# GNN kernel, fourth stage: first product of an edge batch reordered (one 512-column product, then table products, then the turns of gathered rows)

## The diff under test

The first product of a batch is made in another order, and its waits stand elsewhere. The edge-column product is one of 512 columns, starts the bank, and waits only for the bank; the four table products follow the waits for `OT` and the windows; the four turns, now adding into the bank, follow the wait for the gathered rows. No other function is touched.

```diff
             def first_product(i, b, q, t, par):
-                pe.wait_ge(ot_made, t + 1)
-                pe.wait_ge(gathered[3][b], i * (16 * HALF) + 16 * HALF)
-                pe.wait_ge(q_loaded[b], i * (16 * HALF) + 16 * HALF)
                 if not (type(t) is int and t < 2):
                     pe.wait_ge(h1_ready, t - 1)
-
+                whole = bank(2 + par)
+                mm(whole, EW1[:, 0, :], Gw[b][:, q * BATCH:(q + 1) * BATCH, :], start=True, stop=False)
+                pe.wait_ge(ot_made, t + 1)
+                pe.wait_ge(q_loaded[b], i * (16 * HALF) + 16 * HALF)
                 for j in range(BATCH):
-                    to = bank(2 + par)[:, j * P:(j + 1) * P]
-                    mm(to, G[b][:, q * BATCH + j, :], ident[:], start=True, stop=False, is_transpose=True)
-                    mm(to, EW1[:, 0, :], Gw[b][:, q * BATCH + j, :], start=False, stop=False)
-                    last = mm(to, Win[b][:, q * BATCH + j, :], OT[par][:, j, :], start=False, stop=True)
+                    mm(whole[:, j * P:(j + 1) * P], Win[b][:, q * BATCH + j, :], OT[par][:, j, :], start=False, stop=False)
+                pe.wait_ge(gathered[3][b], i * (16 * HALF) + 16 * HALF)
+                for j in range(BATCH):
+                    last = mm(whole[:, j * P:(j + 1) * P], G[b][:, q * BATCH + j, :], ident[:], start=False,
+                              stop=(j == BATCH - 1), is_transpose=True)
                 last.then_inc(h1_product, 1)
```

## The computation

```python
h_EV = jnp.concatenate([h_E, h_V[src_idx], h_V[tgt_idx]], axis=-1)
h = jax.nn.relu(h_EV @ W1 + b1)
h = jax.nn.relu(h @ W2 + b2)
h_message = h @ W3 + b3
msg_sum = jax.ops.segment_sum(h_message, tgt_idx, num_segments=n)
```

## Baseline

| | before |
|---|---|
| median of 3 runs | 6224.09 us (6220.82 to 6238.45) |
| profiled execution, its own time | 6230.57 us |
| its span | 6228.3 us |
| granted TensorE clock, mean of the span | 0.66 |
| PE / DVE / ACT / POOL busy | 64% / 48% / 17% / 72% |

### Profiler output for the unedited kernel

The page is one execution under the profiler, slowest core; times in us unless marked ns, Lnnn a source line. Parts: engine busy times, 40 slices in busy tenths (PEclk is TensorE's granted clock), DMA queues, the critical chain, the costliest instruction groups (busy, mean ns, idle before and its releaser), DMA issues.

```text
span 6228.3 us, 87926 instructions
## 1 busy us (share of the span) xinstructions
PE 3963.4 (64%) x21107; PEld 3320.2 (53%) x21109; DVE 2970.4 (48%) x6786; ACT 1028.9 (17%) x3122; POOL 4490.6 (72%) x4210
## 2 busy tenths in 40 slices
PE   3343434565656555555568888888866666666664
PEld 3333334565656533333358888888544444444443
DVE  6555556555555555556555555555631111111114
ACT  2222223000000100000021111111322222222222
POOL 7777775777777677777756777776148888888884
PEclk6656556656565655655579999999865555555556
DMA  4111112111111211111134555554035555545554
GB/s 158 53 52 53 53 52 61 52 52 52 52 52 52 65 52 53 53 53 53 53 89 146 152 152 151 151 152 136 12 52 73 70 73 70 73 69 73 69 73 103
DMA packets 553804, 484.84 MB, mean 78 GB/s; under 512 B 101081, under 2 KB 480345, under 8 KB 553762
## 3 DMA queue, kind: packets, MB, share of 16 engines
q0 software_dynamic: 226304, 272.90, 21.7%
q1 hardware_dynamic: 321074, 208.24, 11.3%
q10 hardware_dynamic: 6384, 3.21, 0.2%
HBM read 399.56 MB, written 84.39 MB: 78 GB/s over the span
## 4 chain that ended last, share of the span: by engine, by line
DMA 31%; POOL 23%; PE 22%; issue 16%; DVE 4%; ACT 2%; ACTq 1%; DVEq 1%; another core or an unknown queue 0%; POOLq 0%; SPq 0%
POOL space L535 18%; DMA sums<-R,RX 17%; DMA space<-table,IX 8%; PE ps L1408 8%; POOL sums L589 4%; DMA space<-in_x,IX 4%; PE ps L1558 3%; PE ps L1559 3%; PE ps L1568 2%; PE ps L1577 2%; DMA space<-table_p,IX 2%; PE ps L1557 2%; ACT space L637 2%; DVE acc L1004 1%; PE ps L1545 1%
## 5 line engine op out<-in xcount | busy, mean ns | idle before, releaser
L535 POOL DMA_INDIRECT space<-table,IX x1664 | 1583.9, 952 | 576.1 <-issue 512.9
L1408 PE MATMUL ps<-space 128*128 128x128 f32 x4992 | 1140.7, 421 | 1099.3 <-ACT space L637 563.9
L1408 PEld LDWEIGHTS ps<-space 128*128 128x128 f32 x4992 | 1066.7, 325 | 1167.9 <-issue 877.7
L589 POOL DMA_INDIRECT sums<-R,RX x832 | 1287.7, 1548 | 277.7 <-issue 228.6
L1004 DVE TENSOR_TENSOR acc<-acc,ps 128x128 f32 x2496 | 717.0, 287 | 900.4 <-PE ps L1408 639.6
L535 POOL DMA_INDIRECT space<-table_p,IX x832 | 784.9, 943 | 353.6 <-issue 285.0
L535 POOL DMA_INDIRECT space<-in_x,IX x832 | 789.1, 948 | 258.5 <-issue 252.7
L1657 PE MATMUL ps<-Mw,ET 128*128 128x128 f32 x1664 | 428.3, 438 | 492.9 <-ACT Mw L839 492.9
L1310 DVE TENSOR_TENSOR ET<-ps,srcF 128x512 f32<-128x512 f32 x208 | 143.9, 692 | 1180.4 <-PE ps L1657 1166.0
L1657 PEld LDWEIGHTS ps<-Mw,ET 128*128 128x128 f32 x1664 | 367.9, 326 | 552.9 <-ACT Mw L839 413.5
L615 ACT COPY IX<-srcI 128x8 int32 (+1 forms) x418 | 81.3, 195 | 2717.9 <-DMA space<-table,IX 1977.9
(11 more groups left out here) (201 smaller groups left out, 5665.3 us busy)
## 6 DMA issues: line engine op xcount, KB each, us to landing
space<-in_edge_attr_t SPq DMA_DIRECT2D x104, 512.0 KB
space<-table_q SPq DMA_DIRECT2D x832, 64.0 KB
space<-table_x SPq DMA_DIRECT2D x832, 64.0 KB
space<-table,IX POOLq DMA_INDIRECT x1664, 2.5
space<-in_x,IX POOLq DMA_INDIRECT x832
space<-table_p,IX POOLq DMA_INDIRECT x832
sums<-R,RX POOLq DMA_INDIRECT x832, 3.3
sums<-zeros SPq DMA_DIRECT2D x30, 320.0 KB, 4.7
```

Of the source, the lines that this page charges most:

```text
L535: pool.indirect_dma_start(G[b][:, j, :], None, table, bass.IndirectOffsetOnAxis(ap=IX[b][:, j:j + 1].bitcast(u32), axis=0),).then_inc(gath ...
L589: pool.indirect_dma_start(sums_d[table], bass.IndirectOffsetOnAxis(ap=RX[q % 2][:, j:j + 1].bitcast(u32), axis=0), R[q % 2][:, j, :], None ...
L1408: last = mm(bank(2 * b, 2)[:, j * P:(j + 1) * P], rows[:, j, :], O[b][:, j, :], start=True, stop=True)
```

## On the chip

New time over old: 0.9926, so faster.

The changed kernel takes 6182.44 us (median of 4 runs, 6175.07 to 6184.61) against 6225.22 us: a ratio of 0.9926, 95% interval 0.9908 to 0.9943, 42.8 us less. The forecast was 6184 us, range 6173 to 6212.

The account below looks back on a forecast made before the run. The prediction took POOL's gather issue and PE, coupled through the buffers, to bound the fourth stage. Of at most 46 us from POOL's vanished waits it expected 40, other stages unchanged: likeliest 6184 us, range 6173 to 6212.

Parts of the forecast that it names:

- Two chains nearly level, PE's ring through the buffers and POOL's issue: Fourth stage: POOL issues a half's eight gathers in 9.97 us, PE needs 8.96 us at full clock; buffers couple them.
- No streaming is saved by the wide product: The 512-column edge-column product reads the same columns and weight loads were hidden already, so hardly any streaming goes.
- The product that frees the buffer ends about 7.2 us after the last gather of that half was issued: In each fourth-stage half, PE's buffer-freeing product ends about 1.8 us earlier, because 1.8 us of products run before the landing.
- POOL goes on 0.8 to 1.0 us after that product: POOL can refill the buffer at 8.2 us, inside its 9.97, so waits such as the 1.68 us should vanish.
- The sum: 46 us at most, less about 6 us for stretches at the lower clock level: Fourth stage: 832 gathers x (1.302 - 1.247) = 46 us at most; 40 expected, as lower-clock stretches after idling eat slack.
- The way to slower, a stretch at the lower clock behind each short idle of PE: Idle before the turns costs PE 1.85 us each half: 40 us more, 6264 us; chance of over 0.3% slower 0.07.

## Looking back

### Why the prediction was right

The main cause, shown: PE work that does not need the gathered rows now runs while they are in flight, so PE frees each buffer before POOL wants it, and POOL issues its gathers almost without a break. Over the stage POOL idles 42.6 us less ahead of the same 832 gathers, and the median of the kernel is 42.8 us lower. With the same products and all waits put back in front, the time was that of before (ratio 1.001); with the edge-column product again as four narrow ones but the new order, the gain was whole (0.993). PE's wait for the one-hot tile, which the change moved too, is not the cause: in the kernel before, each batch's tile was ready 3.6 us or more before PE's idle time ended.

- *Two chains nearly level, PE's ring through the buffers and POOL's issue.* Held. POOL needs 9.97 us to issue eight gathers, PE 8.96 us a half at full clock. With seven gathers a half the changed kernel fell to 6080.32 us and the stage to 9.0 us a half, PE's own pace.
- *No streaming is saved by the wide product.* Held: 6178.12 us with four narrow products, and a batch takes 4.48 us in both kernels where PE waits for nothing.
- *The product that frees the buffer ends about 7.2 us after the last gather of that half was issued.* Held: 3903.84 to about 3911.0 in the trace, and 7.3 us in the median half from 3300 to 4200 us, against 9.5 before.
- *POOL goes on 0.8 to 1.0 us after that product, so that its waits for PE vanish.* Held but for every 15th half. There POOL starts 3.85 us after PE has freed the buffer, before the change and after it. 7.4 and 3.85 us are more than POOL's 9.97, and a pause of 1.2 to 1.5 us is left. Gaps of more than 0.8 us between gathers, from 3300 to 4100 us, fell from 21 (34 us beyond the ordinary 0.30) to 4 (4 us), and all four are of this kind.
- *The sum: 46 us at most, less about 6 us for stretches at the lower clock level.* This term had the wrong cause. The stage ran at a granted clock of 1.00 after the change, against 0.97 before, so no slow stretch ate slack. What was not recovered is mainly the pause at every 15th half: 5.0 us from 3300 to 4200 us, about 6 us over the stage by estimate. That the forecast came so near is in this part luck. A gather takes 1.256 us rather than 1.247, 7 us over 832. The size itself cannot be judged finer: 40, 42.8 and 46 us all lie inside the interval (0.9908 to 0.9943 is 57 to 35 us).
- *The way to slower, a stretch at the lower clock behind each short idle of PE.* It did not come: PE stood 0.85 us ahead of the turns and went on at full clock (four turns in 0.65 us). Nor is the clock the gain. The kernel before with one further product in each half, to keep PE busy, ran at 0.98 to 1.00 in the stage and took 6228.09 us; the changed kernel with that same product took 6180.5 us.
- How much work must stand ahead of the wait is shown only roughly. With the edge-column product alone ahead of it (0.9 us of 1.8), 28.6 us of the gain came, against 40.9 us for the whole. The buffer was then freed 9.0 us after the last issue in the median half, not 7.3, and most of the loss lies in the pauses at every 15th half, which grew to between 2.2 and 3.2 us.

### What to carry to other kernels

Where an engine waits for several inputs of one accumulation, order the terms by when their inputs arrive, and put each wait directly ahead of its term: the sum is the same, and what the late input's landing holds up shrinks to its own term. The worth of it is read from the engine that fills the buffers: its pace with waits minus its pace without them, times its number of issues (here 832 x 0.055 us). Once that pace is reached, further relief of the consumer gives little; 0.9 us more PE work in each half, placed ahead of the wait, cost nothing here. A gap between two issues should be measured from the moment its buffer came free, and not only by its length: the same delay of 3.85 us showed as an idle time of 1.2 us in one kernel and of 3.1 us in another.

### What the runs showed of the hardware

- In these traces the clock went with the idle stretches and not with the number of products. Before, after 2.7 us without a product, a pair of passes went from 0.39 to 0.64 us a little later, and the stage had a granted clock of 0.97. After the change, with idle stretches of 0.85 us once a half, it had 1.00, and it had 0.99 to 1.00 with the edge-column product as four narrow ones too. With the wide product but all waits in front it had 0.96 to 0.98.
- Float32 turns may come last in an accumulation and add into a bank that other products started, at 0.11 us each (four from 3910.55 to 3910.99), as fast as when they start it (3900.22 to 3900.33 in the kernel before).
- At every 15th half (120 gathers) POOL starts 3.84 to 3.86 us after PE has freed the buffer, and not the ordinary 0.94, in all seven kernels that gather eight a half. With seven a half a gap of 1.76 us comes every 126 gathers, 18 halves. No run here tells its cause.
